# A new order of the FFN steps in a ViT tower that interleaves them with attention, with finer waits

## The edit

ffn_steps() lists the steps anew. After tiles 0 to 2 and the sum, stats and norm of image 0 come the up products of tiles 3, 4 and 5 with the down products 3 and 4, and only then the split of image 0. The last down product of the MLP of image 1 comes behind that split. Behind the sum, stats and norm of image 1 come tiles 6 to 9, then its split, tile 10, and the gate. The table BESIDE places the new list. The waits of the first up product behind a split are for each of its four operands by itself, and its second and third matmul change places. Transposes of the heads alternate between k and q, and the products for the maxima wait for one group of q at a time.

```diff
--- before.py
+++ after.py
@@ -128,7 +128,7 @@
 
     def prepare(a, b):
         return ([("qk", a, b, 0), ("qk", a, b, 1), ("v", a, b)] + [("negmax", a, 0)] * b + beside(f"heads{b}", a, 0)
-                + [(x, a, b, g) for x in "kq" for g in range(3)])
+                + [(x, a, b, g) for g in range(3) for x in "kq"])
 
     out = []
     for a in range(2):
@@ -585,12 +585,12 @@
 
 REST = 99
 BESIDE = [
-    ("start", 0, 2), ("parts", 0, 2), ("heads0", 0, 5), ("ready", 0, 3), ("max0", 0, 1), ("max0", 0, 0),
-    ("max0", 0, 3), ("max0", 0, 1), ("max0", 0, 1), ("max0", 0, 0), ("heads1", 0, 1), ("next", 0, 2),
-    ("both", 0, 2), ("mid", 0, 1), ("end", 0, 6), ("start", 1, 0), ("chain1", 1, 4), ("chain2", 1, 4),
-    ("parts", 1, 2), ("heads0", 1, 0), ("ready", 1, 1), ("max0", 1, 0), ("max0", 1, 0), ("max0", 1, 1),
-    ("max0", 1, 0), ("max0", 1, 0), ("max0", 1, 0), ("heads1", 1, 2), ("next", 1, 1), ("both", 1, 0),
-    ("mid", 1, 0), ("end", 1, 1), ("proj", 1, 2), ("over", 1, REST),
+    ("start", 0, 2), ("parts", 0, 4), ("heads0", 0, 7), ("ready", 0, 0), ("max0", 0, 0), ("max0", 0, 0),
+    ("max0", 0, 0), ("max0", 0, 0), ("max0", 0, 1), ("max0", 0, 0), ("heads1", 0, 1), ("next", 0, 8),
+    ("both", 0, 0), ("mid", 0, 2), ("end", 0, 5), ("start", 1, 0), ("chain1", 1, 4), ("chain2", 1, 4),
+    ("parts", 1, 2), ("heads0", 1, 0), ("ready", 1, 0), ("max0", 1, 1), ("max0", 1, 0), ("max0", 1, 0),
+    ("max0", 1, 1), ("max0", 1, 0), ("max0", 1, 0), ("heads1", 1, 0), ("next", 1, 0), ("both", 1, 2),
+    ("mid", 1, 1), ("end", 1, 1), ("proj", 1, 3), ("over", 1, REST),
 ]
 
 
@@ -600,16 +600,25 @@
 
 
     out = [("split", 2, 0), ("split", 2, 1)]
-    for t in range(NTILE + BEHIND):
+    for c in range(MT2):
+        out.append(("tile", c, 0 if c == BEHIND else None))
+    for d in range(1, MT2):
+        out.append(("tile", None, d))
+    out += [("sum", 0, 0), ("stats", 4, 0), ("norm", 4, 0)]
+    for c in range(MT2, ITILE):
+        out.append(("tile", c, MT2 if c == MT2 + BEHIND else None))
+    for d in range(MT2 + 1, ITILE - 1):
+        out.append(("tile", None, d))
+    out += [("split", 3, 0), ("tile", None, ITILE - 1), ("sum", 0, 1), ("stats", 4, 1), ("norm", 4, 1)]
+    for t in range(ITILE, NTILE + BEHIND):
         d = t - BEHIND
-        if t == ITILE:
-            out += [("norm", 4, 0), ("split", 3, 0)]
-        out.append(("tile", t if t < NTILE else None, d if d >= 0 else None))
-        if d >= 0 and d % MT2 == MT2 - 1:
-            g = d // MT2
-            out += [("sum", 0, g), ("stats", 4, g)] if g < PAIR else [("expert", 0, g)]
-        if t == ITILE + 2:
-            out += [("norm", 4, 1), ("split", 3, 1), ("gate", 0, 0)]
+        out.append(("tile", t if t < NTILE else None, d if d >= ITILE else None))
+        if t == ITILE + MT2:
+            out.append(("split", 3, 1))
+        if d == ITILE + BEHIND:
+            out.append(("gate", 0, 0))
+        if d >= ITILE and d % MT2 == MT2 - 1:
+            out.append(("expert", 0, d // MT2))
     return out
 
 
@@ -703,7 +712,7 @@
         CHAIN = 6 + 3 * NEWTON
         PER = dict(ln_chain=CHAIN * 3 + 1, ln4_chain=12 + 6 * NEWTON, ln_affine=2, ln4_affine=2,
                    ln_out=4, ln4_out=2, y_sum=NBLK, h_beta=1,
-                   res=2, u_copy=1, hi_copy=4, fhi_copy=4, qk_hi=8, neg_hi=4, neg_done=4, pv_done=24,
+                   res=2, u_copy=1, hi_copy=4, fhi_copy=8, flo_copy=4, qk_hi=8, neg_hi=4, neg_done=4, pv_done=24,
                    pair_read=4, third_read=4, rs_done=8, 
                    down_done=NTILE, acc_read=PAIR * NMLP, gate_chain=12, gate_exp=1)
         S = {name: sem(name) for name in PER}
@@ -896,7 +905,7 @@
                 t = slice(b * N, (b + 1) * N)
                 name = ("split", s, b)
                 act.wait_ge(*full(i, name))
-                act.copy(xh[:, t], slot(i, name)[:, 0:N])
+                act.copy(xh[:, t], slot(i, name)[:, 0:N]).then_inc(S["fhi_copy"], 1)
                 act.copy(xch[0:E2, t], slot(i, name)[0:E2, N:2 * N])
                 act.copy(xch[E2:P, t], slot(i, name)[0:E2, N:2 * N]).then_inc(S["fhi_copy"], 1)
 
@@ -920,14 +929,13 @@
                 if b == 1:
                     negmax(i, a, 0)
                 beside((f"heads{b}", a, 0))
+                if isinstance(i, int) and a == 0:
+                    act.wait_ge(cleared, 2 * b + 2)
                 for g in range(3):
                     name = ("k", a, b, g)
                     act.wait_ge(*full(i, name))
                     act.copy(kT[b][:, 2 * g:2 * g + 2, :], slot(i, name)[:, :].rearrange("p (g n) -> p g n", g=2))\
                        .then_inc(read_sem(i, name), 1)
-                if isinstance(i, int) and a == 0:
-                    act.wait_ge(cleared, 2 * b + 2)
-                for g in range(3):
                     name = ("q", a, b, g)
                     act.wait_ge(*full(i, name))
                     act.copy(qT[b][64:P, 2 * g:2 * g + 2, 1, :],
@@ -1007,7 +1015,7 @@
         @block.vector
         def _(dve):
             credit(dve, "ln_chain", "ln4_chain", "ln_affine", "ln4_affine", "ln_out", "ln4_out", "h_beta", "neg_hi", "neg_done",
-                   "rs_done", "pair_read", "acc_read", "gate_chain")
+                   "rs_done", "flo_copy", "pair_read", "acc_read", "gate_chain")
 
             def statistics(after, tiles, blks=range(NBLK)):
 
@@ -1133,8 +1141,9 @@
                 xh, xl, xch, xcl = xparts[1]
                 t = slice(b * N, (b + 1) * N)
                 name, n = ("split", s, b), 2 * (s - 2) + b
-                dve.wait_ge(*at(i, "fhi_copy", n))
-                dve.tensor_tensor(xl[:, t], slot(i, name)[:, 0:N], xh[:, t].bitcast(F32), ALU.subtract)
+                dve.wait_ge(*at(i, "fhi_copy", 2 * n + 1))
+                dve.tensor_tensor(xl[:, t], slot(i, name)[:, 0:N], xh[:, t].bitcast(F32), ALU.subtract)\
+                   .then_inc(S["flo_copy"], 1)
                 dve.tensor_tensor(xcl[0:E2, t], slot(i, name)[0:E2, N:2 * N], xch[0:E2, t].bitcast(F32), ALU.subtract)\
                    .then_inc(read_sem(i, name), 1)
 
@@ -1402,8 +1411,8 @@
                 beside((f"heads{b}", a, 0))
                 for half in range(2):
                     pe.wait_ge(*read(i, ("qk", a, b, half)))
-                for x_, src in (("k", ks), ("q", qs)):
-                    for g in range(3):
+                for g in range(3):
+                    for x_, src in (("k", ks), ("q", qs)):
                         name = (x_, a, b, g)
                         wait_room(pe, i, name)
                         for k in range(4):
@@ -1415,9 +1424,8 @@
 
             def maximum(i, a, b, m):
 
-                if m == 0:
-                    for k in range(3):
-                        pe.wait_ge(*read(i, ("q", a, b, k)))
+                if m < 3:
+                    pe.wait_ge(*read(i, ("q", a, b, m)))
                 half, g = 2 * m // HP, 2 * m % HP // 2
                 names = [("max", a, b, 2 * m), ("max", a, b, 2 * m + 1)]
                 for name in names:
@@ -1482,17 +1490,25 @@
 
                 name, (b, e, m2) = ("up", c), tile_at(c)
                 xh, xl, xch, xcl = (part[:, b * N:(b + 1) * N] for part in xparts[1])
-                if m2 == 0 and e < 2:
-                    pe.wait_ge(*read(i, ("split", 2 + e, b)))
+                n = 2 * e + b
                 wait_room(pe, i, name)
                 for q in range(2):
                     o = slot(i, name)[:, q * N:(q + 1) * N]
                     w = slice((2 * m2 + q) * P, (2 * m2 + q + 1) * P)
                     wh, wl, wc = keep["w1_h"][:, e, w], keep["w1_l"][:, e, w], keep["w1_c"][:, e, w]
+                    new = m2 == 0 and e < 2 and q == 0
+                    if new:
+                        pe.wait_ge(*at(i, "fhi_copy", 2 * n))
                     pe.matmul(o, wh, xh, start=True, stop=False)
+                    pe.matmul(o, wl, xh, start=False, stop=False)
+                    if new:
+                        pe.wait_ge(*at(i, "flo_copy", n))
                     pe.matmul(o, wh, xl, start=False, stop=False)
-                    pe.matmul(o, wl, xh, start=False, stop=False)
+                    if new:
+                        pe.wait_ge(*at(i, "fhi_copy", 2 * n + 1))
                     pe.matmul(o, wc, xch, start=False, stop=False)
+                    if new:
+                        pe.wait_ge(*read(i, ("split", 2 + e, b)))
                     mm = pe.matmul(o, wc, xcl, start=False, stop=True)
                 mm.then_inc(full_sem(i, name), 1)
```

## What the kernel has to compute

```python
h = _L0_tok_ref(x, ...)
h = h + _L0_attn_ref(_layernorm(h))      # 12 heads of 16, softmax, residual, layer norm
h = h + _L0_ffn_ref(_layernorm(h), ...)

def _L0_ffn_ref(x, ...):
    h = _ln(x, ln1_g, ln1_b)
    ...                                  # a second attention of 12 heads, ctx
    x = x + ctx @ out_w.T + out_b
    x = x + _gelu(x @ mlp_w1 + mlp_b1) @ mlp_w2 + mlp_b2     # 192 -> 768 -> 192
    xm = _ln(x, ln2_g, ln2_b)
    gates = softmax(top_k(xm @ gate_w.T + gate_b, 2))        # placed into comb
    for e in range(4):
        he = _gelu(xm @ exp_w1[e] + exp_b1[e])
        moe_out = moe_out + comb[..., e:e + 1] * (he @ exp_w2[e] + exp_b2[e])
    return x + moe_out
```

## Where the time went without the edit

| what | value |
|---|---|
| median of 3 runs | 1533.11 us |
| the profiled execution's own time | 1535.31 us |
| its span | 1533.5 us |
| mean granted TensorE clock, share of full speed | 0.959 |
| busy: TensorE / VectorE / ScalarE | 1344.9 (88%) / 817.6 (53%) / 789.9 us (52%) |
| share of the chain that ended last: TensorE / VectorE / ScalarE / issue | 61% / 15% / 8% / 7% |
| idle of TensorE before the first matmul of an up tile (L1492) | 22.3 us, 20.8 of it for the low half (L1138) |
| idle of TensorE before the products for the row maxima (L1427) | 32.2 us, 25.3 of it for the maxima (L1161) |
| one row maximum on VectorE (L1161), 12 for each image and layer | 683 ns |
| one GELU on ScalarE (L963), two for each tile | 470 ns |

### Its profile

How to read it: one execution, slowest core, us unless ns; L and a number is a source line. 1 busy time by engine, 2 the same in 40 slices (tenths; PEclk the granted TensorE clock), 3 DMA queues, 4 the chain that set the end, 5 groups by cost and what they waited for, 6 DMA issues and landing times.

```text
span 1533.5 us, 28384 instructions
## 1 busy us (share of the span) xinstructions
PE 1344.9 (88%) x9664; PEld 1161.4 (76%) x9664; DVE 817.6 (53%) x2380; ACT 789.9 (52%) x1640; POOL 101.6 (7%) x117
## 2 busy tenths in 40 slices
PE   6965788999899988999899988999899988999889
PEld 3662668796878878796878878796878868796889
DVE  6656636564465636565474646465564645455421
ACT  3634554646464654646454553746455553746332
POOL 7420000000000000000000000000000000000000
PEclk7988898999999999999999999999999999999889
DMA  5630000000000000000000000000000000000000
GB/s 136 142 134 2 1 12 12 2 7 13 7 13 6 2 19 12 2 6 13 8 13 6 2 19 2 12 6 13 8 12 7 2 19 1 13 6 3 16 1 11
DMA packets 25470, 27.69 MB, mean 18 GB/s; under 512 B 3537, under 2 KB 22898, under 8 KB 25173
## 3 DMA queue, kind: packets, MB, share of 16 engines
q1 hardware_dynamic: 23206, 22.64, 5.1%
q0 software_dynamic: 1568, 2.36, 0.7%
q10 hardware_dynamic: 526, 0.54, 0.1%
HBM read 18.44 MB, written 6.68 MB: 16 GB/s over the span
## 4 chain that ended last, share of the span: by engine, by line
PE 61%; DVE 15%; ACT 8%; issue 7%; DMA 1%; DVEq 0%; SPq 0%; ACTq 0%; POOL 0%; PEldq 0%
PE mlp_bank L1510 17%; PE ring L1449 5%; PE ring L1427 5%; PE ring L1492 4%; DVE mx L1161 4%; PE ring L1493 3%; PE ring L1494 3%; PE ring L1495 3%; PE ring L1496 3%; PE ring L1411 3%; PE ctx_bank L1466 3%; ACT keep_prob L947 2%; ACT L879 2%; PE ring L1370 1%; PE ring L1371 1%
## 5 line engine op out<-in xcount | busy, mean ns | idle before, releaser
L963 ACT ACTIVATE gel<-ring,keep_b 128x256 f32<-128x256 f32 x480 | 201.1, 470 | 357.9 <-PE ring L1496 357.6
L1510 PE MATMUL mlp_bank<-keep_w,gel 128*128 128x192 f32 x1920 | 356.0, 330 | 0.0
L1510 PEld LDWEIGHTS mlp_bank<-keep_w,gel 128*128 128x128 f32 x1920 | 319.6, 193 | 0.0
L1161 DVE TENSOR_REDUCE mx<-ring 128x2 f32<-128x512 f32 x384 | 241.4, 683 | 79.0 <-PE ring L1427 77.9
L1492 PE MATMUL ring<-xh,keep_w_h 128*128 128x256 f32 x480 | 161.5, 336 | 22.3 <-DVE xcl L1138 20.8
L1427 PE MATMUL ring<-kT,qT 128*128 128x256 f32 x768 | 134.4, 307 | 32.2 <-DVE mx L1161 25.3
L947 ACT ACTIVATE keep_prob<-ring 128x512 f32<-128x512 f32 x256 | 135.4, 626 | 44.3 <-PE ring L1449 42.7
L1427 PEld LDWEIGHTS ring<-kT,qT 128*128 128x128 f32 x768 | 106.2, 194 | 61.4 <-DVE mx L1161 37.1
L1493 PE MATMUL ring<-xl,keep_w_h 128*128 128x256 f32 x480 | 137.3, 286 | 0.0
L1494 PE MATMUL ring<-xh,keep_w_l 128*128 128x256 f32 x480 | 136.7, 285 | 0.0
L1449 PE MATMUL ring<-qT,kT 128*128 128x512 f32 x384 | 129.6, 437 | 7.9 <-ACT keep_prob L947 5.4
(11 more groups left out here) (242 smaller groups left out, 2160.0 us busy)
## 6 DMA issues: line engine op xcount, KB each, us to landing
h<-h_tokens SPq DMA_DIRECT2D x8, 384.0 KB, 3.3
keep_prob<-h_tokens SPq DMA_DIRECT2D x8, 384.0 KB, 3.7
out<-x SPq DMA_DIRECT2D x16, 192.0 KB, 2.0
keep_w<-in_w SPq DMA_DIRECT2D x1, 2880.0 KB, 9.8
h_tokens<-keep_hout SPq DMA_DIRECT2D x14, 192.0 KB, 2.2
raw<-in_w SPq DMA_DIRECT2D x5, 384.0 KB, 3.6
rawc<-in_w SPq DMA_DIRECT2D x10, 192.0 KB, 5.0
qT<-msT SPq DMA_DIRECT2D x64, 12.0 KB
```

Of the source, the lines that this page charges most:

```text
L963: ins = act.activation(gel[:, c % NGEL, q], slot(i, name)[:, q * N:(q + 1) * N], ACT.Gelu, bias=keep["b1"][:, m:m + 1])
L1161: dve.tensor_reduce(mx[:, n // HP, n % 2, n % HP // 2 * 2:n % HP // 2 * 2 + 2], slot(i, name)[:, :].rearrange("p (g n) -> p g n", g=2), AX ...
L1510: mm = pe.matmul(o[:, k * E:(k + 1) * E], gel[:, c % NGEL, q, k * P:(k + 1) * P], keep["w2"][:, e, m * E:(m + 1) * E], start=False, stop=( ...
```

## Measured

Faster: a run takes 4.6% less time than it did.

The changed kernel takes 1460.89 us (median of 4 runs, 1460.61 to 1468.12) beside 1533.09 us before: the ratio is 0.9538, 95% interval [0.9507, 0.9568]. The forecast was 1497 us, with a range down to 1482 us: it had the direction right, and half of the size (36 us for 72).

What follows compares the result with a forecast made beforehand. TensorE was taken to bound the kernel, its work unchanged, so time moves by idle stretches and the clock granted after them. 1533 - 13 (last FFN) - 23 (seven turns) = 1497 us, range 1482 to 1514.

Steps and rivals of the forecast that it cites:

- 13 us from the last FFN: Last FFN, running alone: of 9.6 us of waits and 6 us of slow-clock loss, some 2 us stay, so 13 us gained.
- 3.3 us from each of seven turns: Loop turns: net gain after new waiting at the maxima and in layer 1; 3.3 us a turn, 23 us in seven.
- The mechanism at the norms and splits: Norms and splits: tiles moved there make TensorE's waits nearly vanish in the last FFN, and mostly go in turns, with their slow clock.
- the price of the heads: Head transposes and maxima waits: no gain was given for their change; only layer 1 heads losing tiles, up to 1 us.
- the bare maxima of layer 0: Layer 0 maxima without tiles: 8.2 us of VectorE beside about 3 us of TensorE products, so about 3 us of waiting.
- partly slow: Layer 0 maxima: part of the expected 3 us of waiting would bring a slow clock; no separate size given.
- up to 1 us in layer 1: Layer 1 of a turn: its heads lose their tiles, costing up to 1 us more.
- 4.5 + 2.02 + about 2 + 0.4 us gained and 3 + 1 us lost: Per turn: first split 4.5, second norm's delay 2.02 and its clock, start split 0.4; against layer 0 maxima and layer 1 heads.
- The wait at the start of a turn: Split at the start of a turn: gains about 0.4 us by the finer waits.
- 6 us for the clock: Last FFN: 14.9 us of busy time at granted clocks of 0.50 and 0.52, of which 6 us was estimated as loss.
- The clock as a cost of its own: TensorE behind idle stretches: the lower granted clock itself costs time, 6 us in the last FFN, about 1.7 us at a turn's first split.

## Review

### Why the prediction was wrong in size

The prediction said: 13 us from the last FFN, 3.3 us from each of seven turns, 1497 us. Measured: 17.9 us, 7.2 us a turn, 1460.9 us.

**The main cause of the 72 us is the new order, and the finer waits at the heads, which gain only together with it.** With the new order alone the kernel took 1493.7 us (ratio 0.973, 95% interval [0.971, 0.9749]); with the heads' change alone 1529.3 us (0.9967); with both 1466.4 us (0.9535). The finer waits at the splits alone took 1527.4 us, 0.5% less, and gave nothing that can be told from the spread on top of the other two. By the cuts of the traces at the start of each FFN, the order brings 3.9 us a turn and 17.0 us in the last FFN, 44 us; the heads, on top of it, 2.85 us a turn, and 3.3 us in the first attention (measured in the old order), 23 us; the splits 0.5 us a turn and 1 us in the last FFN, 4 us; 3 us of the spans' 74.7 are the unchanged tokenizer.

**The mechanism at the norms and splits was right.** Before, TensorE waited in the turn compared here (the one that starts at 561.06 us before and at 539.94 us after) at the norm and the split of image 0 (2.38 and 1.41 us) and at maxima held up by the norm of image 1 (2.02 us), and ran slowly behind both; in the last FFN it waited 6.3 us for norms and 3.3 us for low halves. Afterwards these three waits of the turn are gone, of those in the last FFN 0.53 us are left, and the stretch around the split of image 0 there is busy for 19.98 of 20.00 us at a clock of 1.00.

**The step that failed is the price of the heads, which the sum put at nothing.** The diff alternates the transposes of k and q and lets each pair of maxima wait for its own q group. The sum had no term for it. It did have its counterpart: about 3 us of new waiting at the bare maxima of layer 0, partly slow, and up to 1 us in layer 1, whose heads lose their tiles. With the new order alone the traces show that waiting. From the end of the transposes to the projections behind the maxima it is 7.3 us (576.05 to 583.39) for 4.3 us of work (24 products at 0.125 us and a down product of 1.30 us), so 3.0 us of waiting, and layer 1 is 9.1 us longer for 7.6 us of added tiles, 1.5 us lost. The heads' change then closes a part of what opened: with it the same stretch of layer 0 is 6.4 us (561.98 to 568.41), 2.1 us of waiting, and layer 1 loses nothing. The sum counted the cost of the bare heads and left out the part of the diff that pays it back. That alone is 2.85 x 7 + 3.3 = 23 of the 36 us by which the forecast missed.

**The heads' change gains only in the new order, and its trace in the old order shows what stood in its way.** There it moves the copies of q ahead of the maxima, but on VectorE they stand behind the layer norm chain of image 0: TensorE waits 2.75 us for a bank that such a copy empties, in place of the 2.38 us for the norm, and a turn is only 0.1 us shorter. In the new order no such row is left, and a turn is 2.85 us shorter than with the order alone.

**"Partly slow" was wrong too.** The terms given for a turn, 4.5 + 2.02 + about 2 + 0.4 us gained and 3 + 1 us lost, come to 4.9 us and not to the 3.3 us of the sum, which leaves some 1.6 us for a slow clock behind the bare maxima; the forecast gave no number for it. The new waits come in pieces of 0.45 to 1.28 us with matmuls between them, and the clock is 1.00 in the windows around them. Without the heads a turn gained 7.2 - 2.85 = 4.4 us for the 3.3 us of the forecast, 7 us more in seven turns.

**The wait at the start of a turn was forecast with the wrong sign.** The sum had a gain of 0.4 us for it, by the finer waits. It grew from 1.42 to 2.42 us with the order alone and is 1.97 us in the full change. Two things are known of it: the first up tile got the bank of the split, and waits for VectorE's subtraction in any case, and VectorE starts that subtraction 3.06 us into the turn and not 2.58 us. Why it starts later is open.

**The last FFN was under-sized by 4 to 5 us.** I counted 6.3 + 3.3 us of waits and 6 us for the clock, and took off 2 us. Two windows show 14.8 us of idle time before and 3.9 us after, 10.9 us gained where the sum had 7.6: nothing of the two norms' waits was left, and a wait of 1.93 us ahead of the gate's products had not been among the rows I took. (Of the 3.3 us for low halves, 1.44 us belonged to the split that opens the FFN, which stands behind no norm.) The same 588 matmuls take 88.07 us before and 81.12 us after, so the clock was worth 7.0 us and not 6. The heads' 23 us, the 7 us of the turns and these 5 us are the 36, to within the cuts.

**The clock as a cost of its own** was assumed from the rows, and holds. When 11 to 14 products that nothing reads were put into the old kernel's wait for the norm, the kernel took 1517.3 us and not 1537.0 (0.9874): TensorE's useful work began no earlier, the wait for the low half stayed at 1.41 us, and the clock behind it went from 0.63 to 1.00 in the compared turn. Of the 7.6 us that the compared turn of the changed kernel gains, 3.2 us are the same matmuls taking less time, and 4.4 us are idle time. The Trainium skill, "TensorE: Matmul & The Clock Gate", Part 1, puts it as "the default state is throttled, and activity releases the throttle"; the added products agree with it, as they are activity and nothing else.

Still open: in the new order the split waits' gain was not settled, as the two kernels ran beside different runs of the kernel before, and their intervals overlap fully. Nor was the list of steps run apart from its placement, or the order of the transposes apart from the waits at the maxima.

### What to carry to other kernels

When work is moved away from a place, look for what the same diff does to the waits that this lays bare: here an alternation and a finer wait worth 0.3% before the move were worth 2% after it, and adding up the gains of either part alone would have missed it. Where TensorE waits for a chain of small operations on another engine, count the wait and also the half-speed stretch behind it, by comparing the busy time of the same number of matmuls; in this kernel the second was about 40% of a turn's gain (3.2 of 7.6 us). If no useful work can be moved into such a gap, products that nothing reads and that fit into it can still pay (1.3% here); those that outlasted it by 1.9 us gave it all back. Where banks or buffers are handed out by a plan, look at who had the bank before: a finer wait gives nothing while the bank itself is not free.

### What the runs showed of the hardware that was not expected

The clock is not the same in each turn, though the instructions are. In the changed kernel two stretches with the same program read as follows.

```profile
371.41:467.19 95.78, 89.15 (x667) 79.15 (x667) 58.04 (x188) 56.19 (x118) 5.02 (x6) 0.98 0.03 8
...
706.61:800.72 94.11, 87.66 (x666) 77.66 (x667) 58.00 (x188) 56.20 (x118) 5.02 (x6) 1.00 0.03 9
```

Their idle time is 6.6 and 6.5 us, and 1.5 of the 1.7 us between them are busy time. The windows behind the wait at the start of a turn show where it lies, in the turn that takes 95.78 us and in the compared one, which takes 94.04 us.

```profile
376.00:380.00 4.00, 4.00 (x23) 4.00 (x23) 1.29 (x3) 1.01 (x3) 0.00 (x0) 0.59 0.01 4
...
544.50:548.50 4.00, 4.00 (x34) 4.00 (x34) 1.10 (x2) 2.51 (x6) 0.00 (x0) 1.00 0.02 4
```

So the slow stretch that is left is not at the bare maxima but behind the wait that grew. In the turn cut at 371.41 us that wait is 2.20 us, in the compared one 1.97 us; but another turn with 1.97 us was slow (0.62 in the window from 878 to 882 us), and one with 2.20 us was not (1.00 from 1212.7 to 1216.7 us), so the length of the wait alone doesn't decide it. Two of the seven turns of the changed kernel have it. With the heads' change alone, in the old order, two first layers of seven took 107.1 and 107.7 us at a clock of 1.00, and the others 109.2 to 110.5 us; the kernel before had 108.9 to 109.7 us in all seven. What decides between the two was not found. It may also be the reason for the changed kernel's run of 1468.1 us beside three of 1460.6 to 1461.1: its mean granted clock is 0.977 and not 0.982 to 0.984; no trace of that run shows it.

The new order also has ScalarE load its function table more often, which no forecast had. Before and after:

```profile
L879 ACT ACT_TABLE_LOAD x63 | 80.8, 1283 | 1.1
...
L888 ACT ACT_TABLE_LOAD x79 | 101.4, 1283 | 1.4
```

That is 16 loads of 1.283 us more, 20.6 us of ScalarE in all. No run tells what they cost the kernel's time.
